# Moving the second half of an attention front from ahead of a tile loop into its turns

**Profiler page.** The page is one execution under the profiler, slowest core; times in us unless marked ns, Lnnn a source line. Parts: engine busy times, 40 slices in busy tenths (PEclk is TensorE's granted clock), DMA queues, the critical chain, the costliest instruction groups (busy, mean ns, idle before and its releaser), DMA issues.

```text
span 493.2 us, 5811 instructions
## 1 busy us (share of the span) xinstructions
PE 341.4 (69%) x1491; PEld 243.9 (49%) x1491; DVE 348.4 (71%) x619; ACT 265.0 (54%) x437; POOL 247.8 (50%) x254
## 2 busy tenths in 40 slices
PE   2837666730069989898950593996978977887883
PEld 1536565520058878787840351464644544554542
DVE  6689953749958656575817977684786886797684
ACT  2486222464355575756550549447657657757720
POOL 3475200700006787787458006601757877877850
PEclk9976755955579999999985686698899999999997
DMA  6374000100010111112115000001666677568674
GB/s 175 87 218 106 11 1 1 43 11 0 0 43 29 50 49 45 49 46 46 35 29 175 5 1 0 1 0 31 125 124 128 119 137 150 116 124 155 130 138 118
DMA packets 36213, 35.10 MB, mean 71 GB/s; under 512 B 12165, under 2 KB 30838, under 8 KB 36182
## 3 DMA queue, kind: packets, MB, share of 16 engines
q0 software_dynamic: 7104, 21.90, 21.7%
q1 hardware_dynamic: 29078, 12.84, 9.7%
HBM read 13.29 MB, written 4.65 MB: 36 GB/s over the span
## 4 chain that ended last, share of the span: by engine, by line
PE 30%; DVE 21%; POOL 20%; issue 17%; ACT 8%; DMA 3%; DVEq 0%; SPq 0%; POOLq 0%; ACTq 0%
POOL state L541 10%; POOL xn_tok L545 4%; PE psum L1306 4%; PE psum L1333 4%; POOL g_hi L554 3%; PE psum L1357 3%; PE psum L1413 2%; PE psum L1312 2%; PE psum L1309 2%; PE psum L291 2%; DVE t_hid L1073 2%; PE psum L292 2%; PE psum L293 2%; DVE res L1090 2%; PE psum L1322 2%
## 5 line engine op out<-in xcount | busy, mean ns | idle before, releaser
L1183 DVE TENSOR_TENSOR_SCAN state<-dec,win_t 128x1024 f32<-128x1024 f32 x32 | 73.5, 2296 | 20.6 <-ACT dec L773 20.6
L488 POOL DMA_INDIRECT parts<-t_out,part x39 | 42.4, 1088 | 71.5 <-ACT t_out L703 63.6
L541 POOL TENSOR_SCALAR state<-state,ssm_cb 128x1024 f32<-128x1024 f32 x32 | 50.0, 1563 | 47.6 <-DVE state L1183 44.8
L782 ACT ACTIVATE sil<-psum,vec_t 128x512 f32<-128x512 f32 x64 | 43.1, 687 | 47.6 <-PE psum L293 37.0
L1468 PE MATMUL psum<-hid,g_w 128*128 128x512 f32 x128 | 61.5, 594 | 0.0
L476 POOL DMA_INDIRECT x_tile<-normed,token x39 | 44.1, 1131 | 17.6 <-issue 11.6
L1192 DVE TENSOR_TENSOR hid<-sil,psum 128x512 f32<-128x512 f32 x64 | 41.7, 675 | 14.2 <-ACT sil L782 12.5
L291 PE MATMUL psum<-xn_hi,g_hi 128*128 128x512 f32 x64 | 39.7, 620 | 15.5 <-ACT sil L782 15.5
L1065 DVE TENSOR_TENSOR xt_lo<-psum,xt_hi 128x128 fp32r<-128x128 f32 x39 | 11.4, 291 | 36.7 <-ACT xt_hi L680 36.3
L1333 PE MATMUL psum<-w_out,t_hid_t 128*128 x234 | 35.8, 289 | 1.5 <-ACT t_out L703 1.1
L545 POOL DMA_DIRECT2D xn_tok<-state x32 | 28.7, 896 | 10.1 <-POOL state L541 9.8
(11 more groups left out here) (317 smaller groups left out, 899.0 us busy)
## 6 DMA issues: line engine op xcount, KB each, us to landing
xn_tok<-state POOLq DMA_DIRECT2D x32, 512.0 KB, 4.5
e_raw<-in_L_ffn_w SPq DMA_DIRECT2D x16, 128.0 KB, 2.2
both<-parts SPq DMA_DIRECT2D x4, 512.0 KB, 5.5
e_raw<-in_L_ffn_w SPq DMA_DIRECT2D x8, 176.0 KB, 2.6
res<-in_L_attn_x SPq DMA_DIRECT2D x4, 256.0 KB, 3.5
normed<-rows SPq DMA_DIRECT2D x1, 1024.0 KB, 5.2
g_raw<-in_L_ffn_w SPq DMA_DIRECT2D x16, 64.0 KB, 2.3
g_w<-in_L_ffn_w SPq DMA_DIRECT2D x16, 64.0 KB, 2.4
```

The source lines that it names most:

```text
L488: pool.indirect_dma_start(out=parts, out_offset=bass.IndirectOffsetOnAxis(ap=part[:, n:n + 1], axis=0), in_=t_out[n % ORING][:, :], in_off ...
L541: own(pool.tensor_scalar(state[k][:, :], state[k][:, :], ssm_cb[:, i * GPI + k // 2:i * GPI + k // 2 + 1], 0.0, ALU.mult, ALU.add))
L782: act.activation(sil[:, c % 2, :], ps[c % 2][:, :], ACT.Silu, bias=vec_t[:, V_B1 + c // NBLK:V_B1 + c // NBLK + 1]).then_inc(h_silu, 1)
L1183: dve.tensor_tensor_scan(state[k][:, :], dec[n % DECS][:, at_half], win_t[:, at_half], 0.0, ALU.mult, ALU.add).then_inc(scanned, 1)
```

**Timings so far.**

| what | value |
|---|---|
| time, median of 3 | 494.88 us (494.37 to 495.61) |
| the profiled execution, its own time | 494.93 us |
| its span in the trace | 493.2 us |
| busy: TensorE, VectorE, ScalarE, GpSimd | 341.4, 348.4, 265.0, 247.8 us |
| granted TensorE clock, mean | 0.849 |

**Task.**

```python
# attention part: 4 sequences ("blocks" 0..3) of 512 tokens, width 128
xn = x * lax.rsqrt(jnp.mean(x * x, axis=-1, keepdims=True) + EPS) * rms_scale
q = xn @ wq; k = xn @ wk; v = xn @ wv; a = xn @ wa; g = xn @ wg
a_r, a_i = jnp.split(a, 2, axis=-1)
a_c = lax.complex(a_r, a_i)
a_c = jax.nn.sigmoid(jnp.abs(a_c)) * jnp.exp(1j * jnp.angle(a_c))
# y[t] = a_c[t] * y[t-1] + k[t] * v[t], along the sequence
y = (q * jnp.real(y)) * jax.nn.silu(g)
attn = y @ wo
# experts: 2048 rows, top 2 of 8; out = sum of score * (silu(x w1a) * (x w1g)) w2
```

**Modification.**

- The front's projections run in a listed order with a listed PSUM bank each: the rotations (ar, ai) of all four blocks first. The copies on ScalarE and the operations on VectorE are reordered to it. Ahead of the table VectorE now has the squares of all blocks and the fraction of block 0; after it the fraction of block 1, the late keys and the four queries.
- TensorE starts the loop after the last query and the last gate.
- Signs and turns of all four blocks, and the fractions (`tan_a`, `tan_b`) of blocks 2 and 3, go into turns of the loop (`FR_BESIDE`); the angles of blocks 2 and 3 go on ScalarE into turn 14.
- The back starts in turns 0, 9, 19 and 28, and no more in -2, 8, 18 and 28.

```diff
+        PROJ = ([("ar", 0, 2), ("ai", 0, 3), ("ar", 1, 4), ("ai", 1, 5), ("ar", 2, 2), ("ai", 2, 3), ("ar", 3, 4),
+                 ("ai", 3, 5), ("k", 0, 6), ("v", 0, 7), ("k", 1, 2), ("v", 1, 3), ("g", 0, 4), ("q", 0, 5)],
+                [("k", 2, 6), ("v", 2, 7), ("k", 3, 2), ("v", 3, 3), ("g", 1, 4), ("q", 1, 0), ("g", 2, 4), ("q", 2, 1),
+                 ("g", 3, 4), ("q", 3, 5)])
...
+        LATE = (2, 3)
...
+        FR_BESIDE = {-2: [("sign", 0), ("turn", 0)], -1: [("sign", 1), ("turn", 1)], 3: [("tan_a", 2)], 4: [("tan_b", 2)],
+                     9: [("sign", 2)], 12: [("tan_a", 3)], 13: [("tan_b", 3)], 18: [("turn", 2)], 22: [("sign", 3)],
+                     23: [("turn", 3)]}
+        ANGLES_AT = 14
...
-        BACK_AT = (-2, 8, 18, 28)
...
+        BACK_AT = (0, 9, 19, 28)
```

ScalarE, after the copies of the rotations and two keys:

```diff
-            leave(P0)
-            silu_gates(P0)
-            roots(P0)
             act.wait_ge(table_made, 1)
-            leave(P1)
-            silu_gates(P1)
-            angles(P0)
-            roots(P1)
-            angles(P1)
+            for b in BLOCKS:
+                act.wait_ge(fr_pe, FR_PE["g", b])
+                step(act.activation(t2[b], ps[FR_BANK["g", b]][:, :], ACT.Silu))
+                if b == 0:
+                    leave_key(2)
+                    leave_key(3)
+            for b in LATE:
+                step(act.activation(t3[b], held["ar"][b], ACT.Abs))
...
+            for b in (0, 1):
+                angle(b)
...
+                if n == ANGLES_AT:
+                    for b in LATE:
+                        angle(b)
```

VectorE, ahead of the loop and in it:

```diff
-            keys(P0)
-            squares(P0)
+            key_value(0)
+            key_value(1)
+            for b in BLOCKS:
+                square(b)
+            turn_part("tan_a", 0)
+            turn_part("tan_b", 0)
...
-            queries(P0)
-            tangents(P0)
-            keys(P1)
-            squares(P1)
-            queries(P1)
-            signs(P0)
-            turns(P0)
-            tangents(P1)
-            signs(P1)
-            turns(P1)
+            turn_part("tan_a", 1)
+            turn_part("tan_b", 1)
+            step = Chain(dve, fr_dve, FR_DVE["tan_b", 1])
+            key_value(2)
+            key_value(3)
+            for b in BLOCKS:
+                dve.wait_ge(fr_pe, FR_PE["q", b])
+                dve.wait_ge(fr_act, FR_ACT["silu", b])
+                step(dve.tensor_tensor(held["q"][b], ps[FR_BANK["q", b]][:, :], t2[b], ALU.mult))
...
-            for n in range(-2, NTILE + 1):
+            for n in range(-2, NTILE + 2):
                 if n + 2 < NTILE:
                     split_x(n + 2)
                 if 0 <= n - 1 < NTILE:
                     gate(n - 1)
-                for b, at_step in beside(n):
-                    attention(b, at_step)
+                for name, b in FR_BESIDE.get(n, ()):
+                    turn_part(name, b)
+                for name, b in beside(n, BACK_OPS):
+                    attention(name, b)
```

TensorE, what it waits for ahead of the loop:

```diff
-            pe.wait_ge(fr_dve, len(FR_DVE))
+            pe.wait_ge(fr_dve, FR_DVE["q", NB - 1])
+            pe.wait_ge(fr_act, FR_ACT["silu", NB - 1])
```

More of the change, by code:

```diff
@@ L198, in program @@
         for_front = sb("for_front", [P, 6, TB])
-        front = [[for_front[:, 3 * r + n, :] for n in range(3)] for r in range(2)]
         shared = over(base, nc.sbuf_base)
@@ L233, in program @@
         assert later_base + 6 * TB * 4 <= nc.sbuf_base
-        front += [[front_2[:, 3 * r + n, :] for n in range(3)] for r in range(2)]
+        t1 = [for_front[:, b, :] for b in range(NB)]
+        t2 = [for_front[:, NB + b, :] for b in range(2)] + [front_2[:, NB + b, :] for b in range(2)]
+        t3 = [front_2[:, b, :] for b in range(NB)]
         u_t = xr_tok[:].rearrange("p a b -> p (a b)")
@@ L304, in program @@
         STEPS = 24
[L305 to L325, removed]
@@ L326, in program, with counted @@
-        BACK_AT = (-2, 8, 18, 28)
-        def beside(n):
-            return [(b, n - first) for b, first in enumerate(BACK_AT) if 0 <= n - first <= 10]
+        BLOCKS = range(NB)
+        def counted(steps, ops):
+            table, total = {}, 0
+            for name, b in steps:
+                total += ops[name]
+                table[name, b] = total
+            return table
+        PROJ = ([("ar", 0, 2), ("ai", 0, 3), ("ar", 1, 4), ("ai", 1, 5), ("ar", 2, 2), ("ai", 2, 3), ("ar", 3, 4),
+                 ("ai", 3, 5), ("k", 0, 6), ("v", 0, 7), ("k", 1, 2), ("v", 1, 3), ("g", 0, 4), ("q", 0, 5)],
+                [("k", 2, 6), ("v", 2, 7), ("k", 3, 2), ("v", 3, 3), ("g", 1, 4), ("q", 1, 0), ("g", 2, 4), ("q", 2, 1),
+                 ("g", 3, 4), ("q", 3, 5)])
@@ new lines, in program @@
+        FR_BANK = {(name, b): bank for part_ in PROJ for name, b, bank in part_}
+        FR_PE = counted([(name, b) for part_ in PROJ for name, b, _ in part_], {n: 1 for n in ("k", "v", "ar", "ai", "g", "q")})
+        LATE = (2, 3)
+        FR_ACT = counted([(name, b) for b in BLOCKS for name in ("ar", "ai")] + [("k", 0), ("k", 1), ("abs", 0), ("abs", 1)]
+                         + [("sqrt", b) for b in BLOCKS] + [("silu", 0), ("k", 2), ("k", 3)]
+                         + [("silu", b) for b in (1, 2, 3)]
+                         + [("abs", 2), ("abs", 3)] + [("angle", b) for b in BLOCKS],
+                         {"ar": 2, "ai": 2, "k": 1, "abs": 1, "sqrt": 1, "silu": 1, "angle": 2})
@@ new lines, in program @@
+        FR_BESIDE = {-2: [("sign", 0), ("turn", 0)], -1: [("sign", 1), ("turn", 1)], 3: [("tan_a", 2)], 4: [("tan_b", 2)],
+                     9: [("sign", 2)], 12: [("tan_a", 3)], 13: [("tan_b", 3)], 18: [("turn", 2)], 22: [("sign", 3)],
+                     23: [("turn", 3)]}
+        ANGLES_AT = 14
+        FR_DVE = counted([("kv", 0), ("kv", 1)] + [("m2", b) for b in BLOCKS]
+                         + [(name, b) for b in (0, 1) for name in ("tan_a", "tan_b")] + [("kv", 2), ("kv", 3)]
+                         + [("q", b) for b in BLOCKS] + [what for n in sorted(FR_BESIDE) for what in FR_BESIDE[n]],
+                         {"kv": 1, "m2": 2, "tan_a": 2, "tan_b": 2, "q": 1, "sign": 2, "turn": 4})
@@ new lines, in program, with beside @@
+        FR_OPS = {"sign": 2, "turn": 4, "tan_a": 2, "tan_b": 2}
+        BACK_AT = (0, 9, 19, 28)
+        BACK_STEPS = {"whole": 0, "rest": 1, "wrap": 2, "sin": 3, "double": 4, "spin": 5, "fall_i": 6, "fall_r": 7,
+                      "sum": 8, "wo": 9, "add": 10}
+        BACK_OPS = {"whole": 1, "rest": 1, "wrap": 3, "spin": 2, "fall_i": 2, "fall_r": 2, "sum": 3, "add": 1}
+        def beside(n, names):
+            return [(name, b) for b, first in enumerate(BACK_AT) for name in names if first + BACK_STEPS[name] == n]
@@ L332, in program @@
+        BK_DVE = counted([what for n in range(NTILE + 3) for what in beside(n, BACK_OPS)], BACK_OPS)
+        BACK_ACT = {"sin": 3, "double": 2}
+        BK_ACT = counted([what for n in range(NTILE + 3) for what in beside(n, BACK_ACT)], BACK_ACT)
         CW_STEPS = (4, 4, 5, 5)
@@ L405, in _ @@
             load_group(1, 1)
-            sp.wait_ge(fr_dve, len(FR_DVE))
+            sp.wait_ge(fr_dve, max(FR_DVE.values()))
             sp.dma_start(sw1_raw[:, :, :], sw1.rearrange("e d h -> d e h")).then_inc(late_in, 16)
             sp.dma_start(sw2_sb[:, :, :], sw2.rearrange("e (c h) d -> h (e c) d", h=P)).then_inc(late_in, 16)
-            sp.wait_ge(back_dve, NB * BACK_DVE)
+            sp.wait_ge(back_dve, max(BK_DVE.values()))
             for r in range(ORING):
@@ L620, in _ @@
             step = Chain(act, fr_act)
[L622 to L650, removed]
@@ L652, in _ @@
-            leave(P0)
-            silu_gates(P0)
-            roots(P0)
-            act.wait_ge(table_made, 1)
-            leave(P1)
-            silu_gates(P1)
-            angles(P0)
-            roots(P1)
-            angles(P1)
-            def attention(b, at_step):
-                step = Chain(act, back_act, b * BACK_ACT + 3 * (at_step > 3))
+            for b in BLOCKS:
+                act.wait_ge(fr_pe, FR_PE["ar", b])
+                step(act.activation(held["ar"][b], ps[FR_BANK["ar", b]][:, :], ACT.Copy))
+                step(act.activation(held["decay"][b], held["ar"][b], ACT.Square))
+                act.wait_ge(fr_pe, FR_PE["ai", b])
+                step(act.activation(held["ai"][b], ps[FR_BANK["ai", b]][:, :], ACT.Copy))
+                step(act.activation(t1[b], held["ai"][b], ACT.Square))
@@ new lines, in leave_key @@
+            def leave_key(b):
+                act.wait_ge(fr_pe, FR_PE["k", b])
+                step(act.activation(held["kv"][b], ps[FR_BANK["k", b]][:, :], ACT.Copy))
+            leave_key(0)
+            leave_key(1)
+            for b in (0, 1):
+                step(act.activation(held["q"][b], held["ar"][b], ACT.Abs))
+            for b in BLOCKS:
+                act.wait_ge(fr_dve, FR_DVE["m2", b])
+                step(act.activation(held["decay"][b], t1[b], ACT.Sqrt))
+            act.wait_ge(table_made, 1)
```

(164 more changed lines are left out.)

**After the run.** Faster: a run takes 6.1% less time than it did.

The kernel after takes 464.95 us (median of 9 runs, 464.16 to 466.81); the kernel before took 494.93 us on the same chips (median of 10). The ratio is 0.9388, 95% interval 0.9362 to 0.9415: 30 us less.

A forecast was written before the change was run, and what follows sets the result against it. The prediction took VectorE to bound the stretch ahead of the tile loop. Starting the loop about 41 us earlier, less 10 us given back in it, made 31 us net and 464 us, range 456 to 473 us.

The forecast's parts named there:

- VectorE sets the start of the loop: Ahead of the tile loop: VectorE sets the time, almost without a gap from 90.60 to 135.14 us, while TensorE idles 25.29 us.
- ScalarE's end near 94 us: Ahead of the loop: ScalarE's gates and two blocks' angles, with two table loads of 1.28 us each, end near 94 us.
- About 24 us of VectorE's work leaves the front, and about 10 us more fill the wait behind the tile table: Before the loop: two divisions and four turns, about 24 us, move into it; about 10 us fills VectorE's 13.02 us wait.
- What brings the start forward: Ahead of the loop: moved work and filled wait leave VectorE about 10 us after the table; loop starts about 41 us earlier.
- The loop's bill: In the tile loop: 3 us at the start, 3 us for six turns, 4 us for mid-loop angles; 10 us back.
- What follows the loop is only shifted: Behind the tile loop: the stretch moves earlier with the loop, with no other change claimed.
- The way to be slower: In the loop: VectorE's additions and ScalarE's reloads cost 1.2 us in each of 39 turns, 47 us; slower had chance 0.03.

**Why the prediction was right.**

The main cause of the 30 us: the tile loop starts 41.5 us earlier (ScalarE's first copy of a tile at 95.13 us, not 136.62 us), and gives 11.3 us of it back. It starts earlier because a new order of the operations takes about 21 us of waits from VectorE, and because about 24 us of VectorE's work lie in the loop now. The prediction had 41 us and 10 us, and 464 us in all; 464.95 us were measured. That it came within 1 us says less than it seems, as the single times of the kernel after lie 2.7 us apart. Its points in turn:

- **VectorE sets the start of the loop.** Right for the kernel before, but VectorE did not work "almost without a gap" there: between its first division at 90.60 us and its last turn at 135.14 us it waited 6.5 us in four places. With the work moved, ScalarE takes over for the last step: VectorE ends its queries at 90.80 us and then waits 4.71 us until ScalarE has made two blocks' angles. The prediction had ScalarE's end near 94 us; it was 95.1 us.
- **About 24 us of VectorE's work leaves the front, and about 10 us more fill the wait behind the tile table.** The loop got 22.6 us of VectorE's time, and VectorE's wait at the table fell from 13.02 to 1.16 us. With everything kept ahead of the loop and only the new order and banks, VectorE needed 24.3 us more between the last query and the loop.
- **What brings the start forward.** The prediction gave the 41 us mostly to the moved work. The two terms that it names make only 34 us; it came to 41 us by reading where each engine would end, and left the 7 us between unnamed. They are waits of VectorE behind the table: 9.1 us in the kernel before, none in the kernel after. The sum by the traces is 11.9 us (the wait at the table), 9.1 us (the waits behind it) and 24.3 us (the moved work), less 3.6 us by which the last wait for ScalarE grew: 41.7 us. The runs show two halves: the new order and banks alone start the loop 20.9 us earlier, the move alone, in the old order, 19.1 us. In time they are far from equal. The order alone took 477.01 us, about 19 us less than the kernel before, as its loop is only 0.5 us longer; the move alone took 489.91 us, 6 us less, because it pays the loop's bill in full. On top of the order the move brings 12 us by the times, 10 us by the ratios to the kernel before. The order gains more than the filled 10 us, since it also takes away waits of the two engines for each other: in the old order ScalarE stood still for 7.72 us until VectorE had made the product of key and value of block 2, and VectorE then waited 2.14 us for ScalarE. It also leaves ScalarE three table loads of 1.28 us between 70 us and the loop, in place of six.
- **The loop's bill: 3 us at the start, 4 us for the angles, 3 us in six turns.** By the distances between the first products of successive tiles, the first three are 12.24 us in sum (8.58 before), the two that the angles of blocks 2 and 3 lengthen (turn 14 and the next) are 10.0 us (5.5 before), and all 38 are 120.31 us (108.88 before). That is 3.7, 4.5 and, for the rest, 3.3 us. With the moved operations left out the loop took 118.6 us, as before (118.05 us), so nothing else lengthened it by more than 0.6 us. The 3.7 us at the start are not VectorE's time alone: TensorE's granted clock over the first 12.1 us of tile products is 0.52, against 0.81 before; how much of them the clock makes is not shown. Of the 4.5 us of the angles 3.3 us were gone with copies in their place, which need no table; the other 1.2 us are the four operations' own time or VectorE's work beside them, which the runs do not tell apart.
- **What follows the loop is only shifted.** 238.53 us before, 238.04 us after.
- **The way to be slower** asked for 1.2 us more in each of 39 turns. Most turns without moved work kept their 2.7 to 2.8 us, so the loop did not fall out of step.

Each term of the bill was a little small (0.3 to 0.7 us). For the angles, the missing part is the turn that follows: TensorE stood idle for 4.31 us, its granted clock then fell to the lower level (1.2 GHz; 0.52 from 152.70 to 156.00 us), and that turn took 3.21 us in place of 2.75 us. The Trainium skill, page "TensorE: Matmul & The Clock Gate", Part 1, says that the throttled clock is the default and activity releases it. In this stretch the trace agrees: a pair of products took 0.48 us, then 0.68 us and more after the idle stretch, and 0.49 us again 4 us later. In another stretch it does not: behind the product for the tile table, 13.6 us of work by the records, the clock was still at the lower level (0.50), and there the measurement decides.

A switch of tables costs ScalarE 1.28 us here. The Trainium skill, page "ScalarE: Activation LUTs", section "What ACT_TABLE_LOAD costs", gives 1283 ns for the load, which the trace shows, and adds a drain, 2.66 us in all. The drain is not in this trace: the load starts 0.02 us after the last operation, and the next starts 0.02 us after the load. Two switches at 2.66 us would have made the copies 5.3 us cheaper; the two turns got 3.3 us shorter, the time 2.5 us (4.1 us by the ratios). The measurement decides.

**What to carry to other kernels.**

Before work is moved off a critical stretch, look at the order that is left: here a new order of the same operations, with each wait filled by work that was already due, gave 19 of the 30 us and cost 0.5 us in the loop, while the move alone gave 6 us. Work that is put into a loop's idle turns is not free: 22.6 us of VectorE's time and the angles of two blocks on ScalarE lengthened this loop by 11.3 us, of which the two turns with the angles made 4.5 us, and a bill made turn by turn (work added less idle time there, plus each table load) came within 1.3 us of that. Operations that need another table of ScalarE cost two loads in mid-loop here, 3.3 us with the slower turn behind them; to put them where the switch is due anyway looks better, but was not tried.

**What the hardware showed that was not expected.**

The one-hot product behind the tile table keeps TensorE busy without a gap for 13.6 us by the records (the ends of products are modelled in them), yet its granted clock stays at the lower level throughout, also when projections at the full clock came shortly ahead of it. Windows of the kernel after: the projections ahead, the product, the projections behind it:

```profile
54.00:62.50 8.50, 8.06 (x33) 5.49 (x31) 8.05 (x14) 8.09 (x14) 0.00 (x0) 1.00 0.00 0
66.20:79.80 13.60, 13.60 (x64) 13.60 (x65) 12.07 (x18) 3.81 (x5) 0.00 (x0) 0.50 0.01 2
79.80:84.30 4.50, 4.50 (x13) 3.53 (x13) 3.75 (x8) 2.66 (x4) 2.10 (x5) 0.50 0.04 8
84.60:89.90 5.30, 5.17 (x20) 3.22 (x18) 5.10 (x7) 1.92 (x5) 3.96 (x5) 1.00 0.18 51
```

The group takes 13.94 us in both kernels, though TensorE stood idle for 7.25 us ahead of it before and for 3.48 us after. Only the projections behind it bring the clock back, from 84.6 us on. Whether another shape of this product would run at the full clock was not tried.
